# Self-attention and last phase of a fused decoder: another order of issue on a finer grid, and a wait of the residual for GpSimd's read

## What was changed

All offsets of both AT tables are replaced, on a grid 64 times finer (236800 = 64 x 3700, 121600 = 64 x 1900); since only their sorted order is used, what changes is the order of steps in each engine's queue. Read from the offsets, the repeating part of the self-attention queues changes as follows (s the sequence whose scores are being computed). ScalarE: `hq(s+2)` from behind the last stack copy to ahead of the third one; `k1` behind the second copy of the maxima's rows. VectorE: `h(s+2)` from between the last two stack copies to ahead of the first; `x3` one maximum earlier; the first copy of the maxima's rows ahead of `kb`, the second behind the first repeat of q. TensorE: `down` ahead of the fourth score product, `turn` behind the seventh, the first stack transpose ahead of the third product of `s2`. GpSimd: `xb` behind the next sequence's `qparts`. In the last phase, VectorE's `KV` and `qmax` come ahead of `stats1`, `xm` behind it, and `qkeys` ahead of `y`; TensorE's transposes stand between the products, no longer three of them together ahead of three products. One wait is new: `residual`, from the second round of a buffer on, waits until GpSimd's `residual_bias` has read the x3 that it overwrites.

```diff
--- before.py
+++ after.py
@@ -1759,20 +1759,21 @@
 
 
 
-        AT = {"qk": 9422, "mt": [13128, 13129], "v": 9430,
-           "s2": [13828, 14089, 14168, 14596, 14647, 14680, 14998, 15033],
-           "st": [10718, 10979, 11449, 11646], "av": [14646, 14997, 15060], "ao": 15343,
-           "s1": [11648, 11831, 12229, 12357, 12562, 12845, 12933, 13036], "back": 15347,
-           "oturn": 15548, "down": 8658, "proj": 16184, "turn": 9176, "mr_act": [12112, 12721],
-           "q1": 8707, "k1": 9001, "ex": [12974, 13133, 13224, 13444, 13723, 14834, 14835, 14836],
-           "so_act": [9597, 11135, 11526, 11863], "oT": 15316, "hq": 8231, "oxT": 15644,
-           "xT": 8411, "qb": 8601, "kb": 8602, "mr_dve": [12412, 12413], "vs": 9315,
-           "qa": [9117, 9332], "kparts": 9761, "h": 6566, "so_dve": [9516, 9762, 10193, 10448],
-           "mx": [10764, 10776, 10777, 10778, 11143, 11494, 11642, 12151], "o": 14336, "x3": 7186,
-           "x4": 14757, "xn": 7632, "mparts": 12300, "qparts": 42967, "rstd": 39268, "xb": 43304,
-           "kmag": [6570, 7190], "kout": 8240, "kln": 8300, "kpow": 8420, "kmax": 7700, "kexp": 8705, "kkeys": 8603,
-           "ksort": [9118, 9763, 10195, 10196, 10449], "kchosen": 10450, "kfocus": 10451}
-        PERIOD = 3700
+        AT = {"qk": 322239, "mt": [574483, 575066], "v": 341276,
+          "s2": [582170, 587908, 592825, 603596, 612050, 621773, 662577, 671341],
+          "st": [354599, 382501, 449093, 453950], "av": [607433, 644876, 676842], "ao": 687598,
+          "s1": [456290, 470280, 472646, 509295, 521556, 534106, 534525, 542254], "back": 692363,
+          "oturn": 708110, "down": 269137, "proj": 757590, "turn": 298145, "mr_act": [508296, 536535],
+          "q1": 296726, "k1": 302744, "ex": [549170, 553175, 571882, 581415, 587644, 589356, 593958, 609419],
+          "so_act": [339096, 353277, 439820, 460918], "oT": 677687, "hq": 138502, "oxT": 716945,
+          "xT": 255927, "qb": 252834, "kb": 276201, "mr_dve": [502178, 527189], "vs": 297964,
+          "qa": [284959, 296108], "kparts": 322474, "h": 61176, "so_dve": [315263, 335406, 337556, 368469],
+          "mx": [433058, 434399, 436355, 438893, 460785, 468653, 471429, 472072], "o": 639599, "x3": 199665,
+          "x4": 690637, "xn": 224484, "mparts": 487235, "qparts": 1513531, "rstd": 1448061, "xb": 1824829,
+          "kmag": [99875, 192927], "kout": 192824, "kln": 203790, "kpow": 229976, "kmax": 233793,
+          "kexp": 260504, "kkeys": 262414, "ksort": [276577, 328940, 335793, 352437, 366522],
+          "kchosen": 389561, "kfocus": 496249}
+        PERIOD = 236800
 
         def schedule(steps):
             order = sorted((at + PERIOD * u, at, u) for at in steps for u in range(OWN))
@@ -1918,6 +1919,8 @@
 
             def residual(p, i):
                 dve.wait_ge(s_dn[p], i + 1)
+                if i:
+                    dve.wait_ge(s_xb[p], i)
                 dve.tensor_tensor(x3[p][:, :, :], m0[p][:, :].rearrange("p (t d) -> p t d", t=NT),
                                   srow[:, :, :].to_broadcast([P, NT, D]), ALU.mult).then_inc(s_xs[p], 1)
                 dve.wait_ge(s_xs[p], i + 1)
@@ -2333,13 +2336,14 @@
 
 
 
-        AT = {"stats0": 16569, "rstd": [5263, 11264], "xm": 17155,
-           "turn": [18111, 20115, 21909, 23810], "xT": [17893, 20602, 21292, 23193], "xq": 18112, "kv": 19460,
-           "qout": 18189, "qmag": 18190, "qln": 18732, "qpow": 18733, "qmax": 18988, "qexp": 19171,
-           "qkeys": 19172, "qsort": 19413, "qchosen": 19638, "qfocus": 19792, "KV": 19414,
-           "yp": 20368, "z": 20752, "rz": 20887, "y": 20888, "xp": 21911, "x5": 21988, "xb": 11758,
-           "stats1": 22280, "xn": 22849, "xM": 23914, "x6": 24551}
-        PERIOD = 1900
+        AT = {"stats0": 992155, "rstd": [242884, 667736], "xm": 1047461,
+          "turn": [1045950, 1263732, 1306398, 1443158], "xT": [1104515, 1319021, 1393955, 1517435],
+          "xq": 1049541, "kv": 1068102, "qout": 1151568, "qmag": 1109358, "qln": 1176591, "qpow": 1183972,
+          "qmax": 1153572, "qexp": 1225981, "qkeys": 1207174, "qsort": 1223910, "qchosen": 1227781,
+          "qfocus": 1233157, "KV": 1152412, "yp": 1274315, "z": 1298092, "rz": 1306672, "y": 1333349,
+          "xp": 1323843, "x5": 1370180, "xb": 653256, "stats1": 1404385, "xn": 1456753, "xM": 1464299,
+          "x6": 1539565}
+        PERIOD = 121600
 
         def schedule(steps):
             order = sorted((at + PERIOD * u, at, u) for at in steps for u in range(OWN))
```

## The computation

```python
def reference(x, ctx, ...):
    x = x + L0_attn(layernorm(x))               # delta-rule recurrence
    x = x + L0_xattn(layernorm(x), ctx)
    x = x + L0_ffn(layernorm(x))                # fake-quantised: h = round(clip(silu(gate) * up / scale)); h @ w_down
    x = x + L1_attn(layernorm(x))               # 16 heads of 16: softmax(q k^T / 4) v, then Wp
    x = x + L1_xattn(layernorm(x), ctx, ctx)    # q, k: focus, keep the 11 largest of 16; y = q (k^T v) / z, then Wp
    x = x + L1_ffn(layernorm(x))                # one D x D product, from sparse frequencies, plus bias
    return x

def _focus(x, f):
    x = jnp.abs(jnp.where(x >= 0, x, 0.01 * x)) + EPS
    return jax.nn.softmax(jnp.log(x) * f, axis=-1) * x.mean(axis=-1, keepdims=True)
```

## Where the time went without the edit

| | us |
|---|---|
| median of three runs | 1636.99 |
| the profiled execution's time | 1637.67 |
| its span, slowest core (core 3) | 1635.9 |
| spans of the eight cores | 1620.6 to 1635.9 |
| TensorE busy (share of the span) | 1447.4 (88%) |
| VectorE busy | 1229.8 (75%) |
| ScalarE busy | 916.1 (56%) |
| GpSimd busy | 835.8 (51%) |

### One profiled run, no edit

One profiled execution on the slowest core, in us unless ns is written; L12 is line 12 of the kernel. 1 busy time (PEld: TensorE's weight loads), 2 busy tenths in 40 slices (PEclk: granted clock), 3 DMA queues, 4 the chain that ended last, 5 costly groups with the idle time before them and its releaser, 6 DMA issues. The chain is left out here.

```text
span 1635.9 us, 31663 instructions; the slowest of 8 cores (1620.6 to 1635.9 us)
## 1 busy us (share of the span) xinstructions
PE 1447.4 (88%) x9640; PEld 1149.2 (70%) x9640; DVE 1229.8 (75%) x3490; ACT 916.1 (56%) x2378; POOL 835.8 (51%) x1749
## 2 busy tenths in 40 slices
PE   5699999999999999999999689999758888885787
PEld 4588888888888888888888544444346666663675
DVE  3378888778888777778785568999787776772796
ACT  2356565555656565565655378989624555543342
POOL 2667676657676767666665166896311211110121
PEclk9899999999999999999999889999969999997798
DMA  4245443543333333333331264222100301001010
GB/s 107 55 125 154 117 127 100 122 100 98 97 90 97 89 97 92 95 102 89 101 94 48 72 203 119 78 79 90 52 26 7 81 16 59 8 20 38 15 52 32
DMA packets 206721, 132.68 MB, mean 81 GB/s; under 512 B 67938, under 2 KB 204042, under 8 KB 206554
## 3 DMA queue, kind: packets, MB, share of 16 engines
q1 hardware_dynamic: 204890, 129.81, 28.4%
q10 hardware_dynamic: 1664, 0.86, 0.2%
HBM read 89.65 MB, written 40.98 MB: 80 GB/s over the span
## 5 line engine op out<-in xcount | busy, mean ns | idle before, releaser
L1108 PE MATMUL a_f<-a_xT,a_Wqgv 128*128 128x256 f32 x768 | 191.8, 386 | 4.0 <-ACT a_gT L729 1.4
L838 DVE BATCH_NORM_STATS2 a_stats<-a_x 128x6 f32<-128x256 f32 x384 | 142.8, 414 | 19.5 <-DMA a_x<-in_x 8.3
L1108 PEld LDWEIGHTS a_f<-a_xT,a_Wqgv 128*128 128x128 f32 x768 | 137.3, 192 | 23.8 <-issue 7.7
L573 POOL TENSOR_TENSOR a_Xb<-a_Xb,a_outer 32x14 f32<-32x14 f32 (+6 forms) x448 | 118.5, 264 | 35.1
L569 POOL TENSOR_TENSOR a_outer<-a_Xb,a_Gb 32x14 f32<-32x14 f32 (+6 forms) x448 | 113.1, 252 | 35.3
L1577 PE MATMUL b_g<-b_xT,k_wg 128*128 128x512 bf16 (+1 forms) x384 | 115.8, 383 | 13.9 <-DVE b_h L1530 13.0
L1530 DVE SCALAR_TENSOR_TENSOR b_h<-b_u,b_su,b_si 128x512 f32<-128x512 f32 (+1 forms) x128 | 92.7, 740 | 32.9 <-ACT b_si L1480 21.9
L1517 DVE TENSOR_REDUCE b_parts<-b_h 128x1 f32<-128x1024 f32 x96 | 115.6, 1206 | 0.0
L1577 PE MATMUL b_u<-b_xT,k_wu 128*128 128x512 bf16 (+1 forms) x384 | 115.1, 381 | 0.0
L1432 POOL TENSOR_TENSOR b_h<-b_upp,b_sip 128x512 f32<-128x512 f32 x64 | 81.2, 1269 | 53.4 <-ACT b_upp L1474 26.8
L929 DVE COPY_PREDICATED a_N<-a_pairs,a_h 128x128 f32<-128x128 int32 x192 | 50.8, 303 | 74.8 <-PE a_h L1175 74.7
(11 more groups left out here) (374 smaller groups left out, 4367.1 us busy)
## 6 DMA issues: line engine op xcount, KB each, us to landing
a_x<-in_x SPq DMA_DIRECT2D x64, 256.0 KB, 3.9
a_xT<-in_xT SPq DMA_DIRECT2D x64, 256.0 KB, 2.9
xn_scratch<-a_xno SPq DMA_DIRECT2D x64, 256.0 KB, 2.9
b_x<-xn_scratch SPq DMA_DIRECT2D x21, 512.0 KB, 3.7
a_U_rows<-a_U SPq DMA_DIRECT2D x64, 128.0 KB, 1.8
a_N<-a_N_rows SPq DMA_DIRECT2D x32, 256.0 KB, 3.2
h_scratch<-b_h SPq DMA_DIRECT2D x8, 768.0 KB, 6.5
k_first<-xn_scratch SPq DMA_DIRECT2D x11, 512.0 KB, 3.8
```

Of the source, the lines that this page charges most:

```text
L573: pool.tensor_tensor(Xb[:, 0:r, r + 1:BLK], Xb[:, 0:r, r + 1:BLK], part, ALU.add).then_inc(s_X if r == BLK - 2 else s_inv, 1)
L838: dve.bn_stats(stats[n][p][:, t, :], x[s][:, t, :]).then_inc(s_st[n], 1)
L1108: last = pe.matmul(bank[:, at:at + T], Wqgv[:, m, k, :], xT[s][:, k, :], start=k == 0, stop=k == ND - 1)
```

## On the chip

Run time went down by 0.66%.

The changed kernel takes 1627.4 us against 1637.3 us (medians of four runs each). The ratio is 0.9934 with a 95% interval of 0.9908 to 0.9959: it compares the means, 1626.3 and 1637.2 us, and leaves out one run of the changed kernel, 1714.0 us, in which cores 0 to 3 had a granted clock of 0.88 to 0.90 only. The kernel is faster by 0.66%. Slower had been forecast, by 3 us.

What follows compares the result with a forecast made beforehand. The prediction saw no self-attention engine full on average, but a nearly gapless ScalarE stretch after the scores' maxima, and VectorE nearly full in the last phase. Sum: 1637 + 7 - 2 - 2 = 1640 us, range 1627 to 1648.

Steps and rivals of the forecast that it cites:

- Sorting the new offsets leaves most of each queue as it was: Engine queues of both phases: the new offsets keep most of the order; only the moved steps named were priced.
- The rounding of h ahead of the last two stack copies delays the next scores by 1.0 us a batch, 7 us in all: Self-attention, ScalarE: 1.58 us rounding, 0.57 us absorbed by gaps; last stack copy about 1.0 us later, 7 us over seven batches.
- 2 us back from the product ahead of the transpose of the norm: Self-attention, TensorE: a score product passes the transpose that waited 17.4 us in six batches; only 2 us counted back.
- VectorE's half of the rounding frees little where it left: Self-attention, VectorE: leaving the place between two stack copies frees little, since transposes there wait for ScalarE's copy.
- The residual's new wait costs 0: The residual's new wait is for an addition that GpSimd ended long before, so 0 us.
- At most 0.6 us a batch in the last phase, 2 us back: Last phase: VectorE busy 37.95 of 40 us, so reordering wins at most about 0.6 us per batch; 2 us counted back.
- The other way it might go, 1628 us: Self-attention: half the 17.4 us wait goes, h's rounding hides in unseen slack; 1628 us. Faster by over 0.2%: chance 0.36.

## Looking back

### Why the prediction was wrong, point by point

The forecast was 1640 us, 3 us slower than before. Measured were 1627.4 us against 1637.3 us, 0.66% faster. The largest part of that, and its main cause, lies in the fill of the self-attention pipeline. The time from that phase's first reduction to its first maximum of scores fell from 42.5 to 37.2 us, and the main cause is where VectorE and ScalarE do the once-only steps on the cross-attention's keys. With these steps alone in their new places, the fill took 36.7 us and the kernel 0.997 of the time before (0.9952 to 0.9988). With them alone put back, the changed kernel's fill took 40.4 us and the kernel 0.9969, where the whole change gives 0.9934. By either run they are about half of the gain. The other half has no single cause that was shown: with the key steps put back, the new order of the batch steps still made the fill 2.1 us and the first batch's maxima 2.0 us shorter, and the last phase's new order alone gave a gain that isn't clear of noise.

- *"Sorting the new offsets leaves most of each queue as it was", and the sum priced only the repeating part.* This is the step that failed. The offsets of the once-only key steps were in the diff, but the sum had no term for the fill and no row of it. There work on VectorE stands in the way of the first batch. From the start of TensorE's first score product to VectorE's first maximum it was 4.79 us before, on every core, all of it filled with key steps: a sort (1.31 us), the marking of the chosen elements (1.49 us) and the last step (2.07 us). With the key steps alone moved it is 1.33 us. That is 3.46 of the 5.8 us by which the fill got shorter in that run; the last step alone is worth 1.17 us of it (put back alone, the changed kernel's 1.05 us became 2.22 us), and with the sort 2.52 us. The other 2.35 us are won ahead of that product: before, VectorE waited 2.29 us for the k product and only then made the integer keys (2.13 us, with some 1 us of small followers), ahead of the copies of q's parts, and now part of that work stands inside the wait.
- *The rounding of h ahead of the last two stack copies delays the next scores by 1.0 us a batch, 7 us in all.* The mechanism and the 1.0 us were right; the count was one too high. The stretch from the first exponential to the next batch's first maximum grew from 14.43 to 15.40 us in six batches, and in the seventh, where no h is left to round, to 14.54 us only. With this one step put back the seven batches took 242.5 in place of 248.1 us, 5.6 us less. What was wrong is what it did to the whole: the maxima gave 0.57 us a batch back and the steps between them and the exponentials took 0.2 us more, so that an undisturbed batch went from 34.6 to 35.2 or 35.3 us. By the medians the seven batches took 2.4 us more (245.7 to 248.1), and 4.2 us more than in another kernel with the old order (243.9), not 7.
- *2 us back from the product ahead of the transpose of the norm.* The wait for the norm did go (17.4 us, now 1.8 us for weight loads), but most of it became a wait for the maxima (8.6 us before, 21.5 us after, in the same stretch). The stretch of the maxima shortened by 0.57 us in an undisturbed batch, 14.73 to 14.16 us, and by 2.2 us in the first batch. About 0.4 us of the 0.57 us has another cause than the one that I gave: GpSimd's bias addition no longer runs beside the norm, which takes 0.73 us in place of 1.14 us (in the first batch on core 3, 0.73 in place of 1.67 us).
- *VectorE's half of the rounding frees little where it left.* It was priced for the steady part only. In the fill, the batch steps' new order shortened the time to the first maximum by 2.1 us with the key steps in their old places (42.5 to 40.4 us). The timelines point to this very rounding: before, batch 1's (1.00 and 0.96 us) stood ahead of VectorE's last stack copy, and that copy ended 3.63 us behind the start of its transposes; without it there, 1.74 us. No run moved it alone.
- *The residual's new wait costs 0.* Nothing contradicts it: the residual's first operation is ended by TensorE's down projection, not by GpSimd, where it waits at all.
- *At most 0.6 us a batch in the last phase, 2 us back.* The total fits and the way to it doesn't. The new order of that phase alone gave 0.9991 (0.9977 to 1.0006), about 1.5 us and not clear of none. Its eight results came in 72.3 in place of 77.6 us, which over seven periods is 0.76 us each, above the bound, but the first came 3.6 us later, for which the sum had no term.
- *The other way it might go, 1628 us: half of the wait for the norm goes and the rounding of h hides in a slack.* The number was hit to 1 us, by luck. The rounding did not hide, it cost 5.6 us, and the gain came from the fill.

So 5.3 us of the 9.0 us were in a stretch that the sum didn't contain. With that stretch in it, the same sum would have come to 1634.7 us: the right sign, and still far less than was won.

### What to carry to other kernels

When an order of issue changes, price the fill, the steady part and the drain apart. In a pipeline of eight batches, work done once can outweigh a cost paid in most of them: the key steps' places, moved alone, shortened the fill by 5.8 us, and the rounding cost 5.6 us. Look for once-only work at the places where the first batch's chain goes through the same engine, above all between a product and the step that reads it: 3.46 of the 5.8 us were there. Put it behind that step, or into a wait that the profile shows ahead of a product.

### What the runs showed of the hardware

Moving GpSimd's bias addition (c_xb) changed VectorE's durations. Timelines of core 3 after, of VectorE and of GpSimd:

```profile
1339.25 1.19 DVE L1914 TENSOR_SCALAR c_h<-c_h,c_g 128x1536 f32<-128x1536 f32 x1
1340.48 1.91 DVE L1917 TENSOR_SCALAR c_h<-c_h 128x1536 f32<-128x1536 f32 x1
...
1326.79 0.73 DVE L1943 TENSOR_SCALAR c_xn<-c_x,c_mv,c_rstd 128x256 f32<-128x256 f32 x2
...
1339.59 1.98 POOL L1818 TENSOR_TENSOR c_xb<-c_x,k_bp 128x512 f32<-128x512 f32 x1
```

And of core 3 before:

```profile
1354.17 1.01 DVE L1913 TENSOR_SCALAR c_h<-c_h,c_g 128x1536 f32<-128x1536 f32 x1
1355.22 0.96 DVE L1916 TENSOR_SCALAR c_h<-c_h 128x1536 f32<-128x1536 f32 x1
...
1330.84 1.14 DVE L1940 TENSOR_SCALAR c_xn<-c_x,c_mv,c_rstd 128x256 f32<-128x256 f32 x2
...
1330.24 1.26 POOL L1817 TENSOR_TENSOR c_xb<-c_x,k_bp 128x512 f32<-128x512 f32 x1
```

Alone, the two roundings take 1.01 and 0.96 us; beside the addition they take 1.19 and 1.91 us, and the addition 1.98 in place of 1.26 us. Before, the addition ran beside the norm, which started 0.60 us behind it and took 1.14 us, where it takes 0.73 us with the addition gone. The times fit two engines that take turns by whole instructions: the addition ends at 1341.57 us, which is 1.26 us behind 1340.31 us, about where the first rounding ends (1340.44), and the second ends at 1342.39 us, 0.96 us behind 1341.43 us, about where the addition ends; both fit within 0.14 us. The Trainium skill, in SBUF — State Buffer, section Who interferes with whom, says that VectorE and GpSimd share one pair of ports, that a tensor_scalar of VectorE in a two-port mode contends with GpSimd for it, and that the later one blocks for the whole instruction. The trace agrees with the blocking by turns, by the numbers above; the mode of the roundings is not in it. What the 1.1 us longer rounding costs the changed kernel was not tried.

The stretches also scatter where the code is the same. Batches between the first and the last took about 34.6 us or 36 to 37 us before, on every core. Around the start of one of the longer ones, on core 4, the granted clock was 0.79 in 1328.9 to 1337.0 us, a mean of the full and the half level (2.4 and 1.2 GHz), and the q product's eight matmuls took 3.29 us there; the k product's eight, right behind, took 1.89 us. In the 8.9 us ahead of it the clock was 1.00 and TensorE was busy for 5.13 us. Such stretches fell on other batches in other kernels. Stretches of unchanged code moved by up to 2.8 us: the last phase's first result came after 48.2 us before, with a mean clock of 0.65 on six of the cores, and after 45.4 us with nothing but the key steps moved, with 0.80 on four of them. A single difference of that size between two profiles doesn't show an effect of the order of issue.
